# Causal attention with the rotated part of the scores made once a batch

## The edit

The row scores keep only the 24 rows of a head. They lie in 32-row groups of new buffers, so that two heads' scores stand side by side in different row groups: `near` rows (the first 512 tokens) in two buffers, `far` rows (the others) in one. The rotated rows' scores, with the mask, are made once a batch in 12 pieces, copied by ScalarE from PSUM, and added by VectorE in place of the mask where it takes the maxima. The order within a step becomes query block first, head second. The transposed tiles stay as they are, with two operand buffers in place of three. The stores of the projection put a head's 24 rows together. The places at which pieces of the next stage are joined in (`LENT`) change a little.

```diff
                             if latent:
                                 e.wait_ge(s_r1, PRIME + b * NQ + (t + 1) * NHALF)
-                                e.dma_start(split_dram[t, :, bass.ds(b, 1), :, :].rearrange("n o p t -> p (o n) t"),
-                                            parts[par][:, t, :, :].bitcast(F32)).then_inc(s_out[par], 16)
+                                for n, of in enumerate(RPAIRS):
+                                    e.dma_start(pairs_dram[t, b, :, :, n * HD:(n + 1) * HD, :].rearrange("g j d t -> (g j) d t"),
+                                                parts[par][:, t, of[t], :].bitcast(F32)).then_inc(s_out[par], 16)
...
-
-            NBUF = 3
+            NBUF = 2
+            KPR = len(RPAIRS) * HD
...
+                self.s_first, self.s_of = sem("first_score_rows", False), sem("score_rows", False)
+
+                self.near_q = [buf(f"near_q{i}", [P, HALF], F32R) for i in range(2)]
+                self.near_k = [buf(f"near_k{i}", [P, HALF], F32R) for i in range(2)]
+                self.far_q, self.far_k = buf("far_q", [P, 2, HALF], F32R), buf("far_k", [P, HALF], F32R)
+                self.rope_q, self.rope_k = buf("rope_q", [NROWR, T], F32R), buf("rope_k", [NROWR, T], F32R)
...
+            def load_heads(self, e, s, dst, t, cols, made, turn=0):
+                b, g = divmod(s, NG)
+                for j in range(GH):
+                    at = 32 * ((j + turn) % GH)
+                    e.dma_start(dst[at:at + self.KPR, :].bitcast(F32), pairs_dram[t, b, g, j, :, cols]).then_inc(made, 16)
+
+            NEAR_LOADS, FAR_LOADS = 2 * GH, 3 * GH
+
+            def load_near(self, e, s, made):
+                self.load_heads(e, s, self.near_q[s % 2][:, :], 0, slice(0, HALF), made)
+                self.load_heads(e, s, self.near_k[s % 2][:, :], 1, slice(0, HALF), made)
+
+            def load_far(self, e, s, made):
+
+                self.load_heads(e, s, self.far_q[:, 0, :], 0, slice(HALF, T), made)
+                self.load_heads(e, s, self.far_q[:, 1, :], 0, slice(HALF, T), made, 2)
+                self.load_heads(e, s, self.far_k[:, :], 1, slice(HALF, T), made, 2)
...
+            def load_rope(self, e, b, made):
+                for n, (of_q, of_k) in enumerate(RPAIRS):
+                    for dst, t, part in ((self.rope_q, 0, of_q), (self.rope_k, 1, of_k)):
+                        e.dma_start(dst[n * DR:(n + 1) * DR, :].bitcast(F32), rope_dram[part, b, t * DR:(t + 1) * DR, :]
+                                    ).then_inc(made, 16)
+
+            ROPE_LOADS = 2 * len(RPAIRS)
+
+            def load_first(self, e):
+                self.load_rope(e, 0, self.s_first)
+                self.load_near(e, 0, self.s_first)
+                self.load_far(e, 0, self.s_first)
+                self.load_near(e, 1, self.s_first)
+
+            def scored_first(self):
+                return 16 * (self.ROPE_LOADS + 2 * self.NEAR_LOADS + self.FAR_LOADS)
...
+            def scored_from(self, s):
+
+                loads = 0
+                for p in range(s):
+                    loads += self.FAR_LOADS * (p + 1 < STEPS) + self.NEAR_LOADS * (p + 2 < STEPS)
+                    loads += self.ROPE_LOADS * (p % NG == 0 and p // NG + 1 < B)
+                return 16 * loads
...
+                    for dst, t in ((self.q[at][:, J], 0), (self.k[at][:, :, cols], 1)):
+                        e.dma_start(dst[NROWR:NROWR + self.KPR, :, :].bitcast(F32),
+                                    pairs_dram[t, b, g, :, :, cols].rearrange("j r t -> r j t")).then_inc(self.s_in[at][J], 16)
+                        for n, parts in enumerate(RPAIRS if self.with_rope(s) else ()):
+                            src = rope_dram[parts[t], b, t * DR:(t + 1) * DR, cols].rearrange("r (o x) -> r o x", o=1)
+                            e.dma_start(dst[n * DR:(n + 1) * DR, :, :].bitcast(F32),
+                                        src.broadcast_to([DR, GH, HALF])).then_inc(self.s_in[at][J], 16)
...
+            rope = [wr[:, :, :].rearrange("p n d -> p (n d)"), wqk[:, :, :].rearrange("p n d -> p (n d)"),
+                    wbn[:, :, :].rearrange("p n d -> p (n d)"), wa[:, 0:4, :].rearrange("p n d -> p (n d)")]
+            rope += [buf(f"rope{c}", [P, (c + 1) * P]) for c in range(CPH, NC - 1)] + [cs]
+            pieces = [(c, kh) for c in range(NC) for kh in range(1 + (c >= CPH))]
+            NPIECE = len(pieces)
...
-            LENT = {8: (13, 15, 17, 19, 21, 23), 9: (13, 15, 17, 19, 21, 23), 10: (13, 15, 17, 19, 21, 23), 11: (13, 15, 19, 21, 23),
-                    12: (13, 15, 17, 19, 21, 23), 13: (13, 15, 17, 19, 21, 23), 14: (13, 15, 19), 15: (13, 15, 17, 19)}
+            LENT = {7: (13, 15, 17, 19), 8: (13, 15, 17, 19, 21, 23), 9: (13, 15, 17, 19, 21, 23), 11: (13, 15, 17, 19, 23),
+                    12: (13, 15, 17, 19, 21, 23), 13: (13, 15, 17, 19, 21, 23), 14: (13, 15, 17, 19, 21), 15: (13, 15, 17, 19)}
             step_at = [NP * s + at for s, ats in LENT.items() for at in ats]
             last_of = {NP * s + ats[-1] for s, ats in LENT.items()}
             steps_of = lambda part: in_turn(part(joins[0]), part(joins[1]), part(routed), part(joins[2]))
...
                 n = w - begins(G)
                 if G % 2 == 0:
-                    j, c = divmod(n, 2)
-                    return G, j, [(2 * c, 0, (2 * c + 1) * P, True), (2 * c + 1, 0, (2 * c + 2) * P, True)]
-                j, c = divmod(n, CPH)
-                return G, j, [(c, 0, HALF, False), (c, 1, (c + 1) * P, True)]
+                    c, pair = divmod(n, 2)
+                    return G, c, [(2 * pair + i, (c + 1) * P) for i in range(2)]
+                c, j = divmod(n, GH)
+                return G, CPH + c, [(j, HALF), (j, (c + 1) * P)]
...
+            ROPE_AT = [-LEAD] + [NP * (NG * b - 2) + 14 for b in range(1, B)]
+            rope_at = {ROPE_AT[b] + i: (b, i) for b in range(B) for i in range(NPIECE)}
...
+                    def rope_score(b, i):
+                        c, kh = pieces[i]
+                        width = min(HALF, (c + 1) * P - kh * HALF)
+                        to = bank[i % 4 if b == 0 else 2]
+                        if i == 0:
+                            if b:
+                                bank_free(ahead_of["rope", b])
+                            else:
+                                e.wait_ge(stacks.s_first, stacks.scored_first())
+                        elif b or i >= 4:
+                            e.wait_ge(s_rs, NPIECE * b + (i if b else i - 3))
+                        diagonal = (c + 1) * P - kh * HALF == width
+                        ins = e.matmul(to[:, 0:width], stacks.rope_q[:, c * P:(c + 1) * P], stacks.rope_k[:, kh * HALF:kh * HALF + width],
+                                       start=True, stop=not diagonal, skip_group_check=True)
+                        if diagonal:
+                            ins = e.matmul(to[:, width - P:width], identb[:, :], mask_qk[:, :], start=False, stop=True,
+                                           skip_group_check=True)
+                        ins.then_inc(s_rm, 1)
...
                     def score(w, side):
-                        G, j, sides = score_at(w)
-                        c, kh, width, diag = sides[side]
-                        at, col = G // 2 % NBUF, side * HALF
-                        return e.matmul(wide[w % 2][:, col:col + width], q_st[at][0:KS, G % 2, j, c * P:(c + 1) * P],
-                                        k_st[at][0:KS, j, kh * HALF:kh * HALF + width], start=True, stop=True)
+                        G, c, sides = score_at(w)
+                        (j, width), s, col = sides[side], G // 2, side * HALF
+                        if c < CPH:
+                            group, qs, ks = j, stacks.near_q[s % 2][:, c * P:(c + 1) * P], stacks.near_k[s % 2]
+                        else:
+                            group = (j + 2 * side) % GH
+                            qs = stacks.far_q[:, side, (c - CPH) * P:(c - CPH + 1) * P]
+                            ks = stacks.far_k if side else stacks.near_k[s % 2]
+                        at = slice(32 * group, 32 * group + stacks.KPR)
+                        return e.matmul(wide[w % 2][:, col:col + width], qs[at], ks[at, 0:width], start=True, stop=True,
+                                        tile_position=(32 * group, 0))
...
                             H = half_of(t)
                             if t == begins(H):
+                                e.wait_ge(stacks.s_in[H // 2 % NBUF][H % 2], stacks.loaded(H // 2, H % 2))
                                 e.wait_ge(s_row[H % 2], (H // 2 + 1) * 16)
                             t_score(u)
+                        if t == -LEAD:
+                            for i in range(4):
+                                rope_score(0, i)
                         if scores:
-                            if w == begins(half_of(w)):
```

(147 more changed lines are left out.)

27 lines of the change are left out of this document (8 added, 19 removed).

## The computation

```python
c_kv = x @ W_kv_down
k_rope = _rotary_apply(c_kv @ W_k_rope, cos, sin)
k = (c_kv @ W_k_up).reshape(Bb, Tt, NH, HD)
v = (c_kv @ W_v_up).reshape(Bb, Tt, NH, HD)
q = (x @ W_q).reshape(Bb, Tt, NH, HD)
q_rope = _rotary_apply(x @ W_q_rope, cos, sin)
scale = math.sqrt(HD + D_R)
scores = jnp.einsum('bqhd,bkhd->bhqk', q, k)
scores = scores + jnp.einsum('bqr,bkr->bqk', q_rope, k_rope)[:, None]
scores = scores / scale
causal = jnp.triu(jnp.ones((Tt, Tt), dtype=bool), k=1)
scores = jnp.where(causal[None, None], -jnp.inf, scores)
w = jax.nn.softmax(scores, axis=-1)
attn = jnp.einsum('bhqk,bkhd->bqhd', w, v).reshape(Bb, Tt, D_MODEL)
return attn @ W_o
```

## The kernel as it stood

| | |
|---|---|
| median of three runs | 1919.66 us (1918.8 to 1920.78) |
| profiled execution | 1922.01 us, span 1920.3 us |
| busy over the span: TensorE, VectorE, ScalarE, GpSimd | 1707.4, 1415.9, 1143.7, 626.2 us |
| row scores (L762): matmuls | 768, mean 376 ns |
| maxima (L842) on VectorE | 512, mean 781 ns |
| tiles (L755): matmuls | 768, mean 393 ns |
| exponentials (L908) on ScalarE | 768, mean 494 ns |
| VectorE busy from 280 to 320 us, and from 560 to 600 us | 32.01 and 35.01 of 40 us |
| granted TensorE clock from 280 to 320 us, and from 560 to 600 us | 1.00 and 1.00 |

### Its profile

The page is one execution under the profiler, slowest core; times in us unless marked ns, Lnnn a source line. Parts: engine busy times, 40 slices in busy tenths (PEclk is TensorE's granted clock), DMA queues, the critical chain, the costliest instruction groups (busy, mean ns, idle before and its releaser), DMA issues. The chain is left out here.

```text
span 1920.3 us, 40364 instructions
## 1 busy us (share of the span) xinstructions
PE 1707.4 (89%) x14549; PEld 881.3 (46%) x14549; DVE 1415.9 (74%) x3608; ACT 1143.7 (60%) x2320; POOL 626.2 (33%) x939
## 2 busy tenths in 40 slices
PE   6799999999999778799569999999999999787895
PEld 2366666666655456575312222222233332255662
DVE  6777777777888546532679999999999999457431
ACT  3346666666666443232339999999988887442221
POOL 2422221311221256676430000003300442366773
PEclk9789999999999789888769999999999999689887
DMA  5644554734550034332330000000020100152324
GB/s 168 171 86 78 105 102 84 133 53 84 105 117 20 13 101 80 44 50 31 96 113 19 18 18 22 32 19 19 18 63 24 38 4 2 43 132 30 60 42 82
DMA packets 108007, 120.93 MB, mean 63 GB/s; under 512 B 14360, under 2 KB 72960, under 8 KB 107808
## 3 DMA queue, kind: packets, MB, share of 16 engines
q1 hardware_dynamic: 82784, 100.16, 21.8%
q0 software_dynamic: 24192, 17.38, 6.5%
q10 hardware_dynamic: 832, 0.81, 0.2%
HBM read 81.71 MB, written 35.65 MB: 61 GB/s over the span
## 5 line engine op out<-in xcount | busy, mean ns | idle before, releaser
L1307 DVE TENSOR_REDUCE mx<-wide 128x2 f32<-128x1024 f32 x512 | 597.9, 1219 | 20.6 <-PE wide L1194 13.0
L1350 ACT ACTIVATE pT<-bank 128x512 f32<-128x512 f32 x1024 | 555.8, 596 | 88.8 <-PE bank L1187 75.1
L908 ACT ACTIVATE pT<-bank 128x512 f32<-128x512 f32 (+3 forms) x768 | 340.9, 494 | 233.8 <-PE bank L755 224.5
L842 DVE CUSTOM_DVE_ANT_0 wide<-wide,cs 128x128 f32<-128x128 f32 (+7 forms) x512 | 378.7, 781 | 108.7 <-PE wide L762 103.1
L1187 PE MATMUL bank<-q_st,k_st 51*128 51x512 bf16 x1024 | 332.6, 393 | 11.3 <-ACT pT L1350 3.9
L1203 PE MATMUL bank<-pT,vst 128*32 128x256 f32 x4096 | 329.2, 400 | 0.9 <-ACT pT L1350 0.9
L1194 PE MATMUL wide<-k_st,q_st 48*128 48x512 bf16 x1024 | 311.3, 399 | 16.6 <-DVE mx L1307 13.9
L755 PE MATMUL bank<-q_st,k_st 122*128 122x512 f32 (+3 forms) x768 | 293.6, 393 | 14.7 <-ACT pT L908 11.7
L762 PE MATMUL wide<-k_st,q_st 120*128 120x512 f32 (+3 forms) x768 | 272.5, 376 | 22.6 <-DVE mx L842 14.8
L2087 POOL DMA_INDIRECT acc_rows<-yg,idx x128 | 201.5, 1574 | 97.1 <-DVE yg L2328 60.2
L755 PEld LDWEIGHTS bank<-q_st,k_st 122*128 122x128 f32 x768 | 146.6, 193 | 102.8 <-ACT pT L908 71.9
(11 more groups left out here) (359 smaller groups left out, 1964.4 us busy)
## 6 DMA issues: line engine op xcount, KB each, us to landing
q_st<-rope_split SPq DMA_DIRECT2D x60, 256.0 KB
k_st<-rope_split SPq DMA_DIRECT2D x60, 256.0 KB
qk_split<-parts SPq DMA_DIRECT2D x8, 1024.0 KB
q_st<-qk_split SPq DMA_DIRECT2D x96, 64.0 KB
k_st<-qk_split SPq DMA_DIRECT2D x96, 64.0 KB
qk_parts<-parts SPq DMA_DIRECT2D x8, 768.0 KB, 4.6
acc_rows<-x_sb SPq DMA_DIRECT2D x4, 1024.0 KB, 9.4
x_sb<-acc_rows SPq DMA_DIRECT2D x8, 512.0 KB, 4.1
```

The lines of the kernel that those rows point to most:

```text
L842: return e.tensor_tensor_reduce(seen, seen, future[:, T - width:T], 1.0, LEAST, ALU.add, ALU.max, mx[score_at(w)[0] % 2][:, at:at + 1])
L908: e.activation(pT[:, u % NPB, q0:HALF], bank[place_of[u]][:, q0:HALF], ACT.Exp, scale=scale).then_inc(s_p, 1)
L1307: e.tensor_reduce(mx[G % 2][:, kh, pair:GH:2, c], wide[w % 2][:, :].rearrange("p (r k) -> p r k", r=2), AX.X, ALU.max).then_inc(s_sf, 1)
L1350: e.activation(pT[:, u % NPB, :], bank[place_of[u]][:, :], ACT.Exp, scale=scale).then_inc(s_p, 1)
```

## A guess before measuring

The prediction took TensorE to bound causal attention. Terms -35 + 12 + 5 + 36 + 9 gave some 27 us more, cut to 15 because waiting lets ScalarE catch up: 1934 us, range 1888 to 1968.

## Measured

Slower: a run takes 9.4% more time than it did.

| | before | after |
|---|---|---|
| median, us | 1919.78 (1912.97 to 1923.23, 10 runs) | 2138.14 (2090.03 to 2247.31, 10 runs) |
| profiled execution: span, mean granted clock | 1920.3 us, 0.922 | 2116.3 us, 0.849 |
| last output of causal attention written, profiled execution | 684.4 us | 883.3 us |

The kernel became slower: ratio 1.094, 95% interval 1.089 to 1.0991. The ratio is lower than that of the medians because it leaves out runs over 1.5% above the fastest of their kernel.

A forecast was written before the change was run, and what follows sets the result against it.

The forecast's parts named there:

- the reason given for the direction: Step boundaries in causal attention: TensorE waits for 20 loads needing 11.6 us; 36 us added, rotated loads 9 us more.
- kept 35 us as saved: Row scores of causal attention: pairing side by side could save 57 us over sixteen steps, reduced to 35 for VectorE's limit.
- At full granted clock: Causal attention: TensorE sets the pace, busy 39.04 of 40 us at full granted clock; no term for a lower clock.
- 9 us more for the rotated rows: Causal attention: three rotated loads were to add 9 us to the 36 us of waits.
- The rotated scores, stores and first loads: Added work: rotated scores, mask and ScalarE copies 12 us; longer stores and 34 first loads before the stage 5 us.
- VectorE, expected to limit the gain: Later scores of a causal step: VectorE, at 0.80 of the time already, was to hold TensorE back.
- The 1885 us given for the other side: Causal stage: if the 20 loads arrive within eight iterations, saving less 17 us, about 1885 us; faster had chance 0.30.

## Review

### Why the prediction was wrong

The prediction was 1934 us, in a range of 1888 to 1968, and slower with a chance of 0.60. The direction was right, the size far off, and the reason given for the direction was not the one that acted.

**The main cause.** The row scores went from matmuls over 120 rows to pairs of matmuls over 24 rows in 32-row groups, which run side by side, between tiles that use 122 rows. The pairs cost more than they save: TensorE pays at each change of division and loses granted clock. With this alone undone in the changed kernel (scores over 120 rows of the same buffers, the rows between zeroed, one score after the other, everything else kept) the time is 1965.6 us instead of 2138.1 (1.024 of the time before instead of 1.094), and the stage ends 151.5 us earlier, of a loss of 198.9 us in the profiled executions. It acts in two ways:

- *Drains.* TensorE changes between full rows and row groups twice an iteration.
How the 151.5 us divide between the two is an estimate: at or near full clock, two steps of the changed kernel take 37.9 and 38.8 us, against 33.1 and 36.0 us with full rows. Sixteen times 2.8 to 4.9 us is 45 to 78 us for the drains, net of what pairing saves, and leaves some 74 to 106 us for the clock. The lower numbers for the drains, 2.8 and 45, come from steps at 1.00 in both kernels; behind the upper ones the changed kernel's step is at 0.95.

Point by point:

- "A step's row scores have 18,432 columns, about 8.6 us; two side by side they take 10,752, about 5.0 us": this is the step that failed. It priced pairs by their columns alone and kept 35 us as saved. Pairs do start at the same time, so the columns were counted rightly. But at the way into the pair and out of it, between tiles over all rows, TensorE loses more than the 0.11 us that the second score of 256 columns takes over full rows: 0.84 against 0.68 us for tile, pair, tile. In place of 35 us saved there was a loss of 151.5 us against the same kernel with full-row scores.
- "At full granted clock" was carried over from the kernel before to a loop with other matmuls. No term of the sum had a price for a lower clock; a step of 68.05 us at 0.53, against 43.02 us at 0.96 with full-row scores, shows what that left out.
- The reason given for slower was a wait: the far rows of a step have one buffer, 20 loads were to need 11.6 us in eight iterations of about 10.3, 36 us in all, and 9 us more for the rotated rows. In the changed kernel the 20 loads are issued in 8.2 us (153.47 to 161.69), less than the 9.6 assumed, and TensorE waits for loads only where the six rotated ones come last: 6.3 us in two waits from 130 to 700 us. With full rows, where a step can be as short as 33.1 us, it is 7.1 us for these and 0.6 us for the near rows. A wait of 36 us does not show. That the direction was right is therefore luck in the main.
- The rotated scores, stores and first loads had 17 us in the prediction, 12 of them for the rotated scores. The changed kernel with full-row, unpaired scores is 49 us slower than the kernel before (1965.6 against 1916.7 us); that holds these terms and the loads' wait together. Its two steps with six pieces of the rotated scores each take 35.98 and 36.31 us at full clock, the one without 33.06 us: about 6 us a batch, an estimate, where the prediction had 3. The rest was not measured term by term.
- VectorE, expected to limit the gain, is busy 26 of 38 us at full clock; from 130 to 700 us it waits 214.7 us for row scores.
- The 1885 us given for the other side, if the loads arrive in time, do not follow from the terms: 35 us saved less 17 us added give 1902 us.

### What to carry to other kernels

Between matmuls that use all rows, each visit to row groups has to earn its two drains, here 0.2 to 0.3 us, before it saves anything. Where packed matmuls stand together there is no such change between them: in the plain attention of the kernel before, pairs of 512 columns follow each other after 0.23 us (1301.95 and 1302.18 us, shown below). What packing saves there no run here measured. A matmul over few rows is not only poorly used: here the clock of the whole loop fell with it, wide matmuls included, so rows that are there for nothing else can be worth having. Before cutting rows from a kernel whose granted clock is 1.00, try the narrow form alone in the old loop: here that small edit alone took 2212.8 us against 1917.2.

### What the runs showed of the hardware that was not expected

- In this loop, which shows no idle time, the granted clock fell with the rows of the scores: between 160 and 400 us it was 1.00 with scores over 120 rows, and 0.69 to 0.79 with the same columns over 24 rows, the tiles being the same in both. It is no rule for every loop: in the plain attention of the kernel before, matmuls over 51 and over 48 rows (bf16) start together in pairs, and the clock is 1.00 from 1220 to 1620 us:

```profile
1301.95 0.39 PE L1187 MATMUL bank<-q_st,k_st 51*128 51x512 bf16 x1
1301.95 0.39 PE L1194 MATMUL wide<-k_st,q_st 48*128 48x512 bf16 x1
1302.18 0.39 PE L1187 MATMUL bank<-q_st,k_st 51*128 51x512 bf16 x1
1302.19 0.39 PE L1194 MATMUL wide<-k_st,q_st 48*128 48x512 bf16 x1
1220.00:1620.00 400.00, 391.75 (x3876) 123.29 (x3876) 381.04 (x462) 353.33 (x668) 98.02 (x255) 1.00 0.08 24
```

- A matmul of two columns over 24 rows costs 0.22 us an iteration more than the same over 120 rows, though it streams nothing to speak of.
- The time of the changed kernel scatters with its clock: 2090 to 2247 us over ten runs, with a mean clock from 0.868 down to 0.789, where the kernel before stayed between 1913 and 1923 us.
- A load of 24 rows of 2 KB is issued about every 0.4 us, eight in 3.16 us, where the four-head load before took 0.64 us.
